# A fused graph kernel: edge words unpacked in smaller pieces, two completion waits moved, a third extra expert tile in the edge loop

**Trace summary.** How to read it: one execution, slowest core, us unless ns; L and a number is a source line. 1 busy time by engine, 2 the same in 40 slices (tenths; PEclk the granted TensorE clock), 3 DMA queues, 4 the chain that set the end, 5 groups by cost and what they waited for, 6 DMA issues and landing times. The chain is left out here.

```text
span 2478.2 us, 51522 instructions
## 1 busy us (share of the span) xinstructions
PE 2095.9 (85%) x16664; PEld 1946.4 (79%) x16664; DVE 1486.0 (60%) x4255; ACT 1194.9 (48%) x2847; POOL 1627.4 (66%) x1662
## 2 busy tenths in 40 slices
PE   6758887888889779999868874898888998888888
PEld 5647787888879679999857764887777887777878
DVE  8867756655545456666677534555555455545596
ACT  5343334444443453333325542566666676666462
POOL 7167777766666077777776770777777777777260
PEclk9999888999998999999989986999999999999999
DMA  3143344444544466666644444112221122211355
GB/s 116 46 135 99 99 154 156 154 146 146 187 155 146 136 193 191 186 185 194 196 145 143 129 120 85 23 35 37 37 35 35 34 39 37 35 14 10 108 168 191
DMA packets 182277, 277.72 MB, mean 112 GB/s; under 512 B 67703, under 2 KB 135733, under 8 KB 180949
## 3 DMA queue, kind: packets, MB, share of 16 engines
q0 software_dynamic: 66512, 135.96, 21.3%
q1 hardware_dynamic: 87416, 132.21, 16.4%
q10 hardware_dynamic: 28172, 7.34, 1.4%
HBM read 204.27 MB, written 71.11 MB: 111 GB/s over the span
## 5 line engine op out<-in xcount | busy, mean ns | idle before, releaser
L2061 POOL DMA_INDIRECT nrow<-node_tab,eidx x608 | 574.9, 946 | 204.3 <-issue 182.6
L806 PE MATMUL ps_agg<-oh,msg 128*128 128x128 f32 x3840 | 526.0, 295 | 110.2 <-DMA msg<-table,src_i 102.8
L806 PEld LDWEIGHTS ps_agg<-oh,msg 128*128 128x128 f32 x3840 | 503.8, 210 | 138.2 <-issue 126.5
L1276 POOL DMA_INDIRECT msg<-table,src_i x472 | 468.2, 992 | 216.3 <-issue 139.8
L914 POOL DMA_INDIRECT msg<-table,src_i x488 | 482.2, 988 | 189.8 <-issue 142.3
L2362 PE MATMUL ps_ey<-big,ehid 128*128 128x256 f32 x1280 | 308.8, 384 | 78.0 <-DVE y_keep L2224 77.9
L881 ACT ACTIVATE oh<-iota,nrel 128x128 f32<-128x128 f32 x488 | 156.0, 391 | 403.8 <-PE ps_agg L806 396.7
L2354 PE MATMUL ps_eh<-agg,big 128*128 (+1 forms) x2560 | 323.4, 280 | 25.2 <-PEq L2312 23.1
L2354 PEld LDWEIGHTS ps_eh<-agg,big 128*128 128x128 f32 x2560 | 308.3, 194 | 36.7 <-PEq L2312 23.1
L2362 PEld LDWEIGHTS ps_ey<-big,ehid 128*128 128x128 f32 x1280 | 230.7, 190 | 114.3 <-DVE y_keep L2224 80.7
L1218 ACT ACTIVATE oh<-iota,nrel 128x128 f32<-128x128 f32 x472 | 150.1, 389 | 250.1 <-PE ps_agg L806 243.8
(11 more groups left out here) (324 smaller groups left out, 3279.3 us busy)
## 6 DMA issues: line engine op xcount, KB each, us to landing
a_tab<-big SPq DMA_DIRECT2D x9, 3136.0 KB
big<-a_tab SPq DMA_DIRECT2D x63, 448.0 KB, 3.8
msg<-table,src_i POOLq DMA_INDIRECT x960, 3.0
yx_dram<-y_keep SPq DMA_DIRECT2D x120, 128.0 KB
table<-x_sb SPq DMA_DIRECT2D x14, 896.0 KB, 4.1
agg<-yx_dram SPq DMA_DIRECT2D x11, 1024.0 KB, 7.1
nrow<-node_tab,eidx POOLq DMA_INDIRECT x608
x_sb<-in_x ACTq DMA_DIRECT2D x2, 3072.0 KB
```

The source lines that it names most:

```text
L806: last = t_.matmul(ps[:, h * WIN:(h + 1) * WIN], msg[:, t, h * P:(h + 1) * P], oh[:, t, :], start=(t == 0), stop=(t == GT - 1), skip_group ...
L1276: nc.gpsimd.indirect_dma_start(msg[s][:, t, :], None, g["table2"], bass.IndirectOffsetOnAxis(ap=g["src_i"][:, at:at + 1], axis=0)).then_in ...
L2061: nc.gpsimd.indirect_dma_start(nrow[s][:, t, :], None, node_tab, bass.IndirectOffsetOnAxis(ap=idx[s][:, t:t + 1], axis=0)).then_inc(done, 16)
```

**Starting point.**

| | us |
|---|---|
| median of 3 runs | 2479.75 |
| lowest to highest | 2475.01 to 2479.78 |
| profiled execution, its own time | 2479.86 |
| its span in the profile | 2478.2 |
| TensorE matmuls busy | 2095.9 (85%) |
| GpSimd busy | 1627.4 (66%) |
| VectorE busy | 1486.0 (60%) |
| ScalarE busy | 1194.9 (48%) |

**Reference program.**

```python
def reference(x, src, dst, ...):                       # x: (6250, 256) f32, 100000 edges
    x = x + gnn(src, dst, layernorm(x), W1, b1, W2, b2)  # two graph convolutions
    return x + ffn(layernorm(x), ...)                  # 131072 other edges

def ffn(x, edge_index, ...):                           # HEADS = NUM_EXPERTS = 4
    h = (x @ W_gat).reshape(M, HEADS, NUM_EXPERTS)
    e = leaky_relu(a_src[src] + a_dst[dst], 0.2)       # edges and self loops
    ee = exp(e - segment_max(e, dst)[dst])
    alpha = ee / segment_sum(ee, dst)[dst]
    agg = segment_sum(h[src] * alpha[:, :, None], dst) + b_gat
    scores = layernorm(agg, ln_gamma, ln_beta).reshape(M, HEADS, NUM_EXPERTS).mean(1)
    w, topk_i = softmax of the top 2 of the 4 scores
    for ei in range(NUM_EXPERTS):                      # every expert on every node
        g = where(topk_i == ei, w, 0).sum(-1)
        hh = gelu(x @ W1[ei] + b1[ei])                 # 256 -> 512
        out = out + g[..., None] * (hh @ W2[ei] + b2[ei])   # 512 -> 256
    return out
```

**Change tried.** The unpacking of the edge words, which ran in two pieces at steps 79 and 81 of `aggregate2`, gets more points at which it yields: one piece runs at each of steps 79 to 90, without step 83. The counting of one-hots begins one step later. The wait for the last rows stored by `aggregate2` moves from the end of that block into `finish_nodes`. The store of `dest_tab` gets a semaphore of its own, `dest_st`; `finish_nodes` no longer waits for it at its end, and ScalarE waits for it in `gat_edges` ahead of its first read, after the first three gathers' indices are staged. So that the buffer of this store outlives the block, it moves into columns of `x_sb`. The extra expert tiles of the edge loop become three, at turns 0, 7 and 14. `route`, unchanged, begins at tile `FA = LOOPED + len(EXTRA)`: 8 tiles, 32 units, are left to it. The hunks left out pass the semaphore on, wait for it in the two branches for unusual inputs, and give the same turns to SyncE and TensorE.

```diff
@@ -150,7 +150,9 @@
...
-EXTRA = (0, 9)
+EXTRA = (0, 7, 14)
+NX_TILES = len(EXTRA)
+assert EXTRA[0] == 0 and EXTRA[-1] * SETS * EP < 120
 FA = LOOPED + len(EXTRA)
 NOUT, KEEP = 30, 13
 NDIR = NT - NOUT - KEEP
...
@@ -284,13 +287,17 @@
 
     step(v.tensor_scalar(tmp, rel, 0.0, None, ALU.is_lt))
     step(v.scalar_tensor_tensor(far, rel, float(WIN - 1), tmp, ALU.is_gt, ALU.max))
+    yield
     if n_main is not None:
         step(v.memset(far[:, n_main:], 1.0))
     step(v.tensor_scalar(tmp, left, 0.0, None, ALU.is_ge))
     step(v.tensor_tensor(far, far, tmp, ALU.mult))
+    yield
     step(v.tensor_scalar(tmp, left, float(N), None, ALU.is_lt))
     step(v.tensor_tensor(far, far, tmp, ALU.mult))
+    yield
     step(v.scalar_tensor_tensor(tmp, left, 1.0, far, ALU.add, ALU.mult))
+    yield
     step(v.tensor_scalar(left, tmp, -1.0, None, ALU.add))
     step(v.tensor_reduce(far_max, far, AX, ALU.max))
 
...
@@ -1150,7 +1158,7 @@
         PER = 2
         WORDS = 4
         UNPACK = -(-(WORDS + sorter.before(sorter.CHANGES - 1) + 1) // PER)
-        COUNT = UNPACK + 3
+        COUNT = UNPACK + 4
         assert COUNT + NHE < G2 - 1
 
         def slot_of(n):
...
@@ -1204,7 +1212,6 @@
                 sp.wait_ge(n_row, 2 * hi // CH)
                 sp.dma_start(node_tab[lo * P:hi * P, :].rearrange("(t p) v -> p t v", p=P), row[:, lo:hi, :]).then_inc(n_st, 16)
             sp.wait_ge(gatw, 48)
-            sp.wait_ge(n_st, 16 * (N0 // STORE + 2 + NE))
 
         @b.scalar
         def _(act):
...
@@ -1332,11 +1342,13 @@
                 step(v.tensor_tensor(ed["rel"][:, :].rearrange("p (g t) -> p g t", t=BT),
                                      ed["left"][:, :].rearrange("p (g t) -> p g t", t=BT),
                                      ps_win[:, 0:FG].unsqueeze(2).to_broadcast([P, FG, BT]), ALU.subtract))
+                yield
                 for lo, hi in ((0, H0), (H1, FT)):
                     step(v.tensor_scalar(spare[:, lo:hi], ed["left"][:, lo:hi], float(SAME), -float(SAME), ALU.is_ge, ALU.mult))
                     step(v.tensor_tensor(ed["left"][:, lo:hi], ed["left"][:, lo:hi], spare[:, lo:hi], ALU.add))
-                mark_left(v, step, ed["rel"][:, :], ed["left"][:, :], spare[:, :], sorter.result[:, :],
-                          far_max[:, 0:1], FM * BT)
+                yield
+                yield from mark_left(v, step, ed["rel"][:, :], ed["left"][:, :], spare[:, :], sorter.result[:, :],
+                                     far_max[:, 0:1], FM * BT)
                 dve.sem_inc(s_far, 1)
                 yield
                 dve.wait_ge(s_all, 1)
@@ -1433,8 +1445,8 @@
                 if k < UNPACK:
                     for _ in range(PER):
                         next(steps, None)
-                elif k in (UNPACK, UNPACK + 2):
-                    next(parts)
+                elif k != UNPACK + 4 and k < UNPACK + 12:
+                    next(parts, None)
                 if 0 <= k - COUNT < NHE:
                     count_onehots(k - COUNT)
                 i = k - NODES_AT
...
                     for t in range(i * (NT - N0) // len(X_LATE), (i + 1) * (NT - N0) // len(X_LATE)):
                         with_bias(N0 + t)
-            next(parts, None)
+            for _ in parts:
+                pass
             dve.wait_ge(hused, NHE + 2)
             v.tensor_copy(node["cnt"][:, :], ps_cnt[:, 0:NT])
...
@@ -1526,7 +1539,7 @@
                             last = t_.matmul(ps_apply[h][:, 0:P], x_sb[:, blk, h * P:(h + 1) * P],
                                              ring[n % RING][:, j, :], start=(blk == 0), stop=(blk == NT - 1))
                     last.then_inc(pused, 1)
-                if k == UNPACK + 1:
+                if k == UNPACK + 4:
                     pe.wait_ge(s_row, 1)
                     t_.matmul(ps_win[:, 0:FG], ones[:, :], row_f[:, :], start=True, stop=True,
                               skip_group_check=True).then_inc(s_win, 1)
...
@@ -1585,14 +1598,17 @@
         top = node["top"]
         z = sb("z_g", [P, NT, HEADS])
         spare = sb("spare_g", [P, PIECES * 2 * HEADS], BF16)
-        dest = sb("dest_g", [P, NT, PIECES, 2 * HEADS], BF16)
+        LAST = AGGC // D
+        assert LAST * D == AGGC and LAST + 3 <= N0
+        dest = x_sb[:, LAST:LAST + 3, :].rearrange("p t d -> p (t d)")[:, 0:NT * PIECES * HEADS].bitcast(BF16)
+        dest = dest.rearrange("p (t c h) -> p t c h", t=NT, c=PIECES)
         rest = sb("rest_g", [P, NT, 2 * HEADS])
         spread = sb("spread_g", [P, HEADS + 1])
         ps_x = [c.enter_context(nc.psum_tensor(f"ps_x{s}", [P, 512], F32)) for s in range(B)]
         ps_t = [c.enter_context(nc.psum_tensor(f"ps_t{s}", [P, 512], F32)) for s in range(2)]
...
@@ -1617,8 +1633,8 @@
             sp.wait_ge(S["pad"], 1)
             sp.dma_start(dest_tab[NT * P:AGGC, :], spare[:, :]).then_inc(S["st"], 16)
             with nc.allow_non_contiguous_dma(reason="2048 biases, once"):
-                sp.dma_start(expert["b1"][:, :], eb1.rearrange("e (c p) -> p (e c)", p=P)).then_inc(S["small"], 16)
-            sp.dma_start(expert["b2"][:, :, :], eb2.partition_broadcast(P)).then_inc(S["small"], 16)
+                sp.dma_start(expert["b1"][:, :], eb1.rearrange("e (c p) -> p (e c)", p=P)).then_inc(S["st"], 16)
+            sp.dma_start(expert["b2"][:, :, :], eb2.partition_broadcast(P)).then_inc(S["st"], 16)
             def store_rows(k):
                 sp.wait_ge(S["row"], k + 1)
                 sp.dma_start(node_tab[AT[k] * P:AT[k + 1] * P, :].rearrange("(t p) v -> p t v", p=P),
...
-                         dest[:, :, :, :].rearrange("p t c h -> p t (c h)")).then_inc(S["st"], 16)
-            sp.wait_ge(S["small"], 32)
+                         dest[:, :, :, :].rearrange("p t c h -> p t (c h)")).then_inc(dest_st, 16)
+            sp.wait_ge(g["n_st"], g["n_st_all"])
             sp.wait_ge(S["x1st"], 16 * NB)
             sp.wait_ge(S["ex"], 16)
-            sp.wait_ge(S["st"], 16 * (NB + 2))
+            sp.wait_ge(S["st"], 16 * (NB + 3))
 
         @b.gpsimd
...
@@ -1718,6 +1734,7 @@
             guard = ad[:, :, 1, :]
             step(v.tensor_tensor(guard, ad[:, :, 0, :], top[:, 1, 0, :].unsqueeze(1).to_broadcast([P, NT, HEADS]), ALU.add))
             step(v.scalar_tensor_tensor(guard, guard, 0.2, guard, ALU.mult, ALU.max))
+            dve.wait_ge(g["n_st"], g["n_st_all"])
             split(v, step, ad[:, :, :, :].rearrange("p t a h -> p t (a h)"), lambda i: dest[:, :, i, :], rest[:, :, :])
             dve.sem_inc(S["tab"], 1)
             step(v.tensor_tensor(z[:, :, :], as_[:, :, :], ad[:, :, 0, :], ALU.add))
...
@@ -2039,8 +2058,10 @@
             @b.sync
             def _(sp):
                 sp.sem_inc(S["yfree"], NE)
-                for lo, hi, before in ((0, EXTRA[1] * PER_LOOP, NE), (EXTRA[1] * PER_LOOP, NOUT, 2 * NE)):
-                    with sp.Fori(lo, hi) as i:
+                turns = EXTRA + (NOUT // PER_LOOP,)
+                for x in range(NX_TILES):
+                    before = (x + 1) * NE
+                    with sp.Fori(turns[x] * PER_LOOP, turns[x + 1] * PER_LOOP) as i:
                         for e in range(NE):
                             n = i * NE + e
                             sp.wait_ge(S["y"], n + before + 3)
...
@@ -2130,17 +2152,20 @@
 
                 for j in range(3):
                     stage(j, j, S["idx"])
+                act.wait_ge(dest_st, 16)
+                for j in range(3):
                     windows(j, j)
                 extra(0)
                 turned(0, 0)
                 turned(1, 1)
                 weights(0, 0)
-                with act.Fori(0, EXTRA[1]) as i:
-                    body(i, NE)
-                extra(1)
-                with act.Fori(EXTRA[1], FI - 1) as i:
-                    body(i, 2 * NE)
-                body(FI - 1, 2 * NE, last=True)
+                turns = EXTRA + (FI - 1,)
+                for x in range(NX_TILES):
+                    if x:
+                        extra(x)
+                    with act.Fori(turns[x], turns[x + 1]) as i:
+                        body(i, (x + 1) * NE)
+                body(FI - 1, NX_TILES * NE, last=True)
 
                 left = act.value_load(ed["left_i"][0:1, 0:1], min_val=0, max_val=1)
                 with act.If(left > 0):
...
@@ -2261,19 +2286,21 @@
                 extra(0)
                 body(0, NE, first=True)
                 KI = NOUT // PER_LOOP
-                with dve.Fori(1, EXTRA[1]) as i:
-                    body(i, NE)
-                extra(1)
-                body(EXTRA[1], 2 * NE, fresh=True)
-                with dve.Fori(EXTRA[1] + 1, KI) as i:
-                    body(i, 2 * NE)
-                body(KI, 2 * NE, keep=1)
+                turns = EXTRA + (KI,)
+                for x in range(NX_TILES):
+                    if x:
+                        extra(x)
+                        body(turns[x], (x + 1) * NE, fresh=True)
+                    if turns[x] + 1 < turns[x + 1]:
```

(51 more changed lines are left out.)

**Predicted.** Gathers were taken to set the unpacking stage and the edge loop, TensorE's back-to-back units the end of route. Terms 7 + 6 - 1 + 12 = 24 us won gave 2455.5 us, between 2446 and 2467.

**After the run.** New time over old: 0.9888, so faster.

The changed kernel takes 2449.32 us (median of 4 runs, 2446.53 to 2453.37), the kernel before 2478.2 us (median of 4 runs beside them). The ratio is 0.9888, 95% interval 0.9872 to 0.9904: 28.9 us less. The profiled execution of the changed kernel took 2450.33 us, with a span of 2448.3 us; the span of before is 29.9 us longer.

The account below looks back on a forecast made before the run.

Parts of the forecast that it names:

- Unpacking: In the stage where VectorE unpacks edge words: gathers set its end, so 7 of GpSimd's 9.5 us lost can be won.
- deduction for longer steps: In the unpacking stage: one piece per step still makes some steps longer than their four gathers, so 7 of 9.5 us count.
- Start of the edge loop: Before ScalarE's first index: without the wait for the table's store gathers start earlier, 5 us, and 1 us for earlier rows.
- Edge loop: Gathers set the loop's length, so a further expert tile of 14.0 us mostly fits TensorE's waiting time; 1 us lost.
- Route: At the end: four units fewer take away 14.0 us of TensorE, four second VectorE instructions add about 2; net 12 won.
- The strongest way to slower: Edge loop: extra tile delays gather indices, costing 14 us and more; other parts only move waits; about 2485 us; slower given 0.04.

**Why the prediction was right.**

The kernel became 28.9 us faster because three stretches lost time that nothing else needed: GpSimd's gathers in the second graph layer no longer stop while VectorE unpacks (8 us), the edge loop no longer waits for the destination table to land before it starts (8 us), and four units of expert work moved from the end, where TensorE was the engine that finished last, into the edge loop, whose length the gathers set (13 us). 2455.5 us was forecast (24 us off 2479.75, rounded) and 2449.3 us measured; the direction and the four places were right, and three of the four terms were too small.

- **Unpacking, forecast 7 us.** The claim was that the gathers end the stage, so that GpSimd's idle time of 9.47 us behind the second block is what the stage can win, less something for longer steps. In the trace all the idle time is gone, 9.8 us with that behind the first block, and the last gather comes 8.0 us earlier; the difference is gathers that took 1.0 us longer and a stage that began 0.8 us later. With the two blocks put back alone, an idle time of 8.02 us was back, the gathers ended 7.0 us later, and the kernel took 2460.5 us. The deduction for longer steps wasn't needed: GpSimd fills four buffers ahead, and in the whole stage it never waited for one longer than the 0.31 us that it takes to issue.
- **Start of the edge loop, forecast 5 us for the table and 1 us for the rows.** The first term was too small, the second was not there. The idle time of ScalarE ahead of the first index fell from 12.79 to 4.71 us. I had left more of it to the barriers; what remains with them is 4.7 us, and the rest was the landing of the store, 10.9 us after its issue in the kernel before. With both waits put back the first index came 7.8 us later, 7.4 us of it idle time, and the kernel took 2459.0 us. The rows had landed before the barrier was through: in the kernel before the last of them landed at 1494.6 us, and the next block's first instruction came at 1498.0. VectorE idled 3.72 us with that wait put back and 4.11 us without.
- **Edge loop, forecast 1 us lost.** Right in kind, and the loss itself is not there. With two, three and four extra tiles the time from the first gather to the last was the gathers' own busy time and 184 us, within 0.1 us. The loop did come out 1.0 us longer, because its gathers took 1.0 us longer; that this is the forecast number is chance, since with two tiles they took 574.9 us in one trace and 579.4 in another. TensorE still idles: in the kernel before it was busy for 675.9 of 759.0 us of the loop, after for 687.5 of 760.0.
- **Route, forecast 14 us less of TensorE and 2 us more of VectorE.** The first size is exact: TensorE's closing run, in which it does units back to back, became 14.06 us shorter. The second was too large: that run began 0.9 us sooner after the start of the stage in the kernel before, and 0.6 us sooner with one tile taken away again. What made up for the rest of the four second instructions is not shown. From VectorE's first instruction in the stage to the end of the last matmul it took 143.2 us before, 130.1 us after, and 143.6 us with the tile taken away, when the kernel took 2466.1 us.
- **The strongest way to slower, 2485 us,** was that the extra tile holds back the indices of the gathers and costs the loop its 14 us. GpSimd waits for indices 21.8 us before and 15.5 us after, of which 19.3 and 11.2 us lie ahead of the first gather. That way was not taken, not even with a fourth tile, where GpSimd waited 15.2 us.

The limit of this trade lies in `route`, not in the loop. In the kernel before, VectorE's last addition of stored outputs ended at 2454.7 us and TensorE's last matmul at 2472.7: a margin of 18 us. After the change it is 4 us (2438.9 and 2442.9). The last additions, of the kernel before and then of the changed kernel:

```profile
2452.60 2.06 DVE L2599 SCALAR_TENSOR_TENSOR big<-big,r_gate 128x256 f32<-128x256 f32 x5
```

```profile
2436.86 2.06 DVE L2627 SCALAR_TENSOR_TENSOR big<-big,r_gate 128x256 f32<-128x256 f32 x5
```

A fourth tile in the loop used the margin up: TensorE ended at 2439.1, VectorE at 2443.9, `route` up to there became 4.3 us shorter, and 3.0 us of that went again because the last six output tiles are stored only behind VectorE's last additions. The kernel took 2449.4 us, no less than with three.

About 1 us of the difference between the two profiled executions belongs to no part of the change that the runs could show. TensorE's sums of the last step of `aggregate2` took 3.51 us before and 2.46 us after, but 3.59 to 3.75 us in all four experiments. TensorE's granted clock over them was 0.56 of full speed before, 0.79 after and 0.50 to 0.54 in the experiments, between its levels of 1.2 and 2.4 GHz, after waits of 2.6 to 4.4 us for gathered rows; before and after it had waited the same 2.6 us, so why the clock differed stays open. A slow start of `route`, by contrast, cost nothing. TensorE's first 32 up-projection instructions there took 5.98 us before and 3.84 us after, at granted clocks of 0.62 and 1.00; with both waits put back they took 5.21 us at 0.72, and from VectorE's first instruction to the last matmul the stage still took 130.06 us, against 130.07 in the changed kernel.

**What to carry to other kernels.**

Work that an engine does in one block is paid by whoever feeds on its buffers: look for the idle time behind it on the engine that ends the stage, and expect about that time back when the block is cut into pieces shorter than the slack that the buffers give. Before work is moved into a stage, check that another engine sets that stage's length and compare that engine's busy and issue time with the stage, as here 575.9 + 184 us against 760; then ask at the place that it leaves how far behind the second engine is, since the gain ends there (18 us here, so one tile of 14 us and hardly a second), and what is stored only when that engine is done. A wait for a store belongs where the data are read, but it is worth only what the store still lacks when the barrier comes: 8 us for a table issued at the end of a block, nothing for rows issued 8 to 9 us before the next block began.

**What the runs showed of the hardware.**

- The store of the destination table writes 6272 rows of 48 bytes, 301 KB in all, and landed 10.2 to 11.6 us after its issue in the traces of before, after and with both waits back, some 26 to 30 GB/s. While it ran, from 1529 to 1531 us in the changed kernel, all transfers of the core together moved 39 GB/s, against 366 GB/s from 2312 to 2320 us, at the start of `route`. The Trainium skill's page "DMA: Bandwidth & Descriptors", section "Specifications", gives 512 bytes as the least transfer for full rate; the trace agrees in kind, but no run varied the size of the rows.
- VectorE's additions in `route` are slower while GpSimd adds the kept outputs. Timeline of the changed kernel, of VectorE and of GpSimd beside it:

```profile
2353.26 4.16 DVE L2627 SCALAR_TENSOR_TENSOR big<-agg,r_gate,big 128x256 f32<-128x256 f32 x5
...
2402.67 1.67 DVE L2627 SCALAR_TENSOR_TENSOR big<-agg,r_gate,big 128x256 f32<-128x256 f32 x4
```

```profile
2355.48 1.66 POOL L2688 TENSOR_TENSOR agg<-agg,y_keep 128x256 f32<-128x256 f32 x2
...
2399.17 1.65 POOL L2688 TENSOR_TENSOR agg<-agg,y_keep 128x256 f32<-128x256 f32 x2
```

Five additions take 4.16 us in the one place, 0.83 us each; four of the same form take 1.67 us, 0.42 us each, after GpSimd's last addition. Of the 120 additions of stored outputs in this trace, the 41 that overlap one of GpSimd's took 1.04 us on the mean, and the other 79 took 0.47 to 0.49 us each, also the 13 of them that lie between two of GpSimd's additions. That is some 23 us more of VectorE, an estimate from these means. The Trainium skill's page "SBUF — State Buffer", section "Who interferes with whom", says that a VectorE instruction with two inputs in SBUF contends with a GpSimd instruction that reads SBUF; these rows agree, though no run here took GpSimd's additions away. It bears on the limit named above, since VectorE ends `route` once a fourth tile is moved.
